# Input squares of 32 by 32 turned by VectorE in place of TensorE transposes, in a graph layer in float32

## The chip, the cores and the metric

The kernel runs on one core of one Trainium2 chip. The metric is the time of one execution on the device in microseconds (us); lower is better. The numbers before come from three timed runs and from one more execution that the profiler recorded. In the profile PE is TensorE (PEld its weight loads), DVE is VectorE, ACT is ScalarE, POOL is GpSimd and SP is SyncE, which here only issues DMAs.

## The reference, cut

There are 32 graphs of 256 nodes with 128 features each, all in float32. `x` is [32, 256, 128] and `adj` is [32, 256, 256], a symmetric matrix of zeros and ones.

```
xc     = x transposed to [128 features, 256 nodes]
h      = relu(bn1(conv1_w @ xc));  h = bn2(conv1d(h, conv2_w, 17 taps, pad 8))
x_conv = relu(h + xc)
s      = x @ w_se.T + b_se                       # 3 numbers per node
A      = exp(-|s_n - s_m|^2) * adj               # 256 x 256 per graph
x_nmp  = A @ relu(x @ w_msg.T + b_msg)
g      = GRU(input=[x_conv, x_nmp], state=x)     # gates r, z, n
x      = layernorm(x + g)
h      = (1 + eps) * x + adj @ x
out    = layernorm(x + relu(h @ W1 + b1) @ W2 + b2)
```

## The kernel before, in words

The 32 graphs are worked through in 16 pairs. A pair is one iteration of a loop written out by hand for each engine; five programs (sync, gpsimd, scalar, vector, tensor) run side by side and meet only at semaphores, so the order on an engine is the order of the code. Features lie on the partitions, and the 2 x 256 nodes of a pair are the 512 columns of most tiles. A product in float32 is made of three matmuls on a high and a low part of each operand (`x_hi`, `x_lo` and so on), which is why most copies on ACT have a subtraction on DVE behind them.

**Inputs.** `load_x` and `load_adj` bring a pair with one DMA each, in pieces of 1 KB and 2 KB, nodes on partitions. PE turns them through an identity matrix: `turn_x` (four transposes into a PSUM bank), for the pair three ahead (`head(i)`), and `turn_adj` (eight transposes into banks DA and DB). ACT copies the turned x out twice (`copy_x`: `x_hi` and `xT`), DVE makes `x_lo` (`split_x`). `mask` on DVE multiplies the turned adjacency with `expd`, `adj_diagonal` (DVE) and `adj_off_diagonal` (ACT) copy it to `adjT`, the first with 1 + eps added on the diagonal. Even and odd nodes of a graph stand apart in the columns, which the 1 KB pieces bring with them.

**The convolution** of 17 taps is done for two pairs at once (`q`), at seven points of a fast algorithm: `v_unit_first`, `v_other`, `v_differences` and `v_infinite` prepare the points `v_t` on DVE, ACT and DVE split them (`v_first`, `v_second`), PE multiplies (`point_minus`, `point_plus`, `point_infinite`), and DVE joins the products: `conv_pair` makes a sum and a difference in `m_pm`, `conv_sum` adds them with two instructions into `yc`, `conv_out_infinite` adds the last. Per two pairs that is three `conv_sum`, two of them in the even iteration and one in the odd. `conv_second` then gives `xc_lo`, which PE needs for `conv_gates`.

**The chain of one iteration.** `conv_gates` ends the reset gate; ACT's `reset_gate` gives `r_t`, DVE's `new_gate` gives `u`, ACT's `update_gate` gives `n_t`, POOL subtracts (`d`), DVE's `state_out` gives `yT`; in the next iteration PE turns it (`turn_y`), DVE takes statistics (`ln1_tiles`, `ln2_tiles`, `join_halves`), POOL takes the root (`scale_shift`) and ACT applies it (`ln1_apply`) to give `x1`. POOL then adds a bias (`add_b2`) and builds the rows for the distances (`build_lr`, 13 short instructions).

The place where DVE's part of the inputs stands in the loop:

```
                if i >= 1:
                    ins = ln1_tiles(i)
                    join_halves(i, ln_slots(i), ins)
                ...
                if head(i) is not None:
                    split_x(head(i))
                if even and i >= 1:
                    conv_pair(q, 1)
                elif ahead is not None:
                    conv_pair(ahead, 0)
                mask(i)
                adj_diagonal(i)
```

The last pair stands behind the loop, in halves of one graph.

Of the kernel before, what the change touches and what calls it, by code (L numbers as in the profile page):

```python
# [13 lines left out]
def build_program(nc, x, adj, w_se, b_se, conv1_w, bn1_g, bn1_b, bn1_m, bn1_v, conv2_w, bn2_g, bn2_b, bn2_m,  # L14
# [68 lines left out]
    x_pairs = x.rearrange("(i b) (m p) d -> i m b p d", b=BP, p=2)  # L83
    adj_pairs = adj.rearrange("(i b) (m p) c -> i m b p c", b=BP, p=2)
    out_pairs = out.rearrange("(i b) (m p) d -> i m b p d", b=BP, p=2)

    with ExitStack() as ctx:
# [314 lines left out]
        def _(sp):  # L402
            def load_x(k):
                if k >= NAT_RING:
                    sp.wait_ge(x_turned, k - NAT_RING + 1)
                sp.dma_start(x_nat[k % NAT_RING][:], x_pairs[k]).then_inc(x_loaded[k % NAT_RING], 16)

            def load_adj(i):
                if i >= 2:
                    sp.wait_ge(adj_turned, i - 1)  # L410
                sp.dma_start(adj_nat[i % 2][:], adj_pairs[i]).then_inc(adj_loaded[i % 2], 16)

            def store(i):
# [1222 lines left out]
```

## Time and profile before

| | |
|---|---|
| median of 3 timed runs | 436.55 us (434.97 to 437.92) |
| the profiled execution's own time | 435.79 us |
| its span in the trace | 434.0 us |
| PE busy in the span | 409.9 us (94%) |
| DVE busy | 339.4 us (78%) |
| ACT, POOL busy | 264.4 us (61%), 122.4 us (28%) |
| mean granted TensorE clock | 0.988 of full speed |

The profiled execution's own time is 1.8 us longer than its span. A busy share is a mean over the whole span; a stretch of two pairs (49.3 us, since the convolution joins two pairs) repeats six times in the middle, so a single such stretch shows what waits for what.

### The profile page before, as it was taken

The numbers are of one execution on the slowest core, as the hardware profiler recorded it, in microseconds if no ns is written. First come the engines' busy times: TensorE is split into PE (matmuls) and PEld (weight loads), VectorE is DVE, ScalarE is ACT, GpSimd is POOL, SyncE is SP. The second block draws the span as 40 slices with busy tenths as digits, with TensorE's granted clock in tenths as the row PEclk, the third lists the DMA queues.
The fourth block names the chain that finished last, engine by engine and source line by source line (L and its number), as shares of the span: only waits on it lengthen the run. The fifth ranks groups of instructions, "written<-read, shape, count | busy, mean of one in ns | idle before, by whom it ended". The sixth has DMA issues, their size and how long they took to land.

```text
span 434.0 us, 7275 instructions
## 1 busy us (share of the span) xinstructions
PE 409.9 (94%) x2510; PEld 362.5 (84%) x2510; DVE 339.4 (78%) x738; ACT 264.4 (61%) x505; POOL 122.4 (28%) x313
## 2 busy tenths in 40 slices
PE   7999879999999999999999999999999999999884
PEld 7899768898889888898889888888889888888653
DVE  6898857688868988688868988688877977685765
ACT  3567365566675657566675757656675755646464
POOL 5221031150505114150504214150503315150334
PEclk9999969999999999999999999999999999999998
DMA  8502001020201102020200202010010101000001
GB/s 225 200 25 75 0 26 48 2 72 26 72 26 36 62 2 72 26 72 26 72 27 25 74 2 72 26 49 26 17 57 0 61 14 51 24 2 24 2 24 48
DMA packets 14921, 19.47 MB, mean 45 GB/s; under 512 B 1011, under 2 KB 10630, under 8 KB 14758
## 3 DMA queue, kind: packets, MB, share of 16 engines
q1 hardware_dynamic: 14590, 17.77, 12.9%
q10 hardware_dynamic: 168, 1.12, 0.7%
q0 software_dynamic: 128, 0.13, 0.3%
q8 instruction: 20, 0.33, 0.3%
q14 instruction: 15, 0.12, 0.1%
HBM read 14.82 MB, written 4.19 MB: 44 GB/s over the span
## 4 chain that ended last, share of the span: by engine, by line
PE 41%; DVE 36%; ACT 10%; issue 7%; POOL 6%; DVEq 0%; POOLq 0%
PE ps L1193 6%; PE ps L1407 6%; PE ps L1195 6%; PE ps L1194 6%; POOL d L541 5%; DVE yc L911 5%; PE ps L1424 3%; ACT n_t L657 2%; DVE v_t L878 2%; DVE u L965 2%; DVE yT L975 2%; DVE d L973 2%; DVE u L968 2%; PE ps L1363 2%; PE ps L1374 2%
## 5 line engine op out<-in xcount | busy, mean ns | idle before, releaser
L1193 PE MATMUL ps<-v_hi,w_hi 128*128 128x256 f32 x272 | 82.8, 305 | 1.1 <-ACT ghn L644 0.6
L541 POOL TENSOR_TENSOR d<-xT,n_t 128x512 f32<-128x512 f32 x15 | 22.9, 1529 | 211.8 <-ACT n_t L657 211.8
L1194 PE MATMUL ps<-v_lo,w_hi 128*128 128x256 f32 x272 | 78.0, 287 | 0.0
L1195 PE MATMUL ps<-v_hi,w_lo 128*128 128x256 f32 x272 | 77.9, 286 | 0.0
L1193 PEld LDWEIGHTS ps<-v_hi,w_hi 128*128 128x128 f32 x272 | 52.0, 191 | 4.8 <-DVE v_lo L883 3.3
L1194 PEld LDWEIGHTS ps<-v_lo,w_hi 128*128 128x128 f32 x272 | 52.0, 191 | 0.5
L1195 PEld LDWEIGHTS ps<-v_hi,w_lo 128*128 128x128 f32 x272 | 52.0, 191 | 0.0
L623 ACT ACTIVATE v_hi<-v_t 128x552 fp32r<-128x552 f32 (+1 forms) x32 | 19.4, 606 | 24.4 <-DVE v_t L849 22.2
L604 ACT ACTIVATE expd<-ps 128x1024 f32<-128x1024 f32 x16 | 16.4, 1024 | 28.7 <-PE ps L1363 28.7
L911 DVE SCALAR_TENSOR_TENSOR yc<-m_pm,ls,yc 128x512 f32<-128x512 f32 x48 | 33.7, 743 | 0.0
L1465 PE MATMUL ps<-gin,hidden 128*128 128x128 f32 x256 | 31.2, 275 | 0.9 <-ACT hidden L683 0.9
L1465 PEld LDWEIGHTS ps<-gin,hidden 128*128 128x128 f32 x256 | 30.0, 192 | 1.9 <-issue 1.7
L1407 PE MATMUL ps<-amask,msg 128*128 128x256 f32 x128 | 30.3, 379 | 0.0
L1407 PE MATMUL ps<-adjT,x 128*128 128x256 f32 x128 | 30.2, 379 | 0.0
L883 DVE TENSOR_TENSOR v_lo<-v_t,v_hi 128x552 fp32r<-128x552 f32 (+1 forms) x32 | 21.1, 659 | 10.7 <-ACT v_hi L623 10.6
L965 DVE SCALAR_TENSOR_TENSOR u<-r_t,ghn 128x512 f32<-128x512 f32 x16 | 11.1, 696 | 22.8 <-ACT r_t L649 22.8
L513 POOL TENSOR_TENSOR rstd<-var,minus_half 128x8 f32<-128x8 f32 (+2 forms) x20 | 27.9, 1395 | 0.0
L664 ACT ACTIVATE x<-ps,shift,rstd 128x128 f32<-128x128 f32 x64 | 24.2, 461 | 5.2 <-POOL shift L515 5.1
L1407 PEld LDWEIGHTS ps<-adjT,x 128*128 128x128 f32 x128 | 24.2, 190 | 3.3
L1407 PEld LDWEIGHTS ps<-amask,msg 128*128 128x128 f32 x128 | 23.6, 189 | 3.5 <-issue 0.4
L691 ACT ACTIVATE late<-late,shift,rstd 128x128 f32<-128x128 f32 x60 | 24.7, 487 | 0.2 <-POOL shift L515 0.2
L521 POOL TENSOR_TENSOR late<-x,b_row 128x512 f32<-128x512 f32 (+1 forms) x17 | 22.5, 1327 | 5.5 <-ACT x L664 3.8
(192 smaller groups left out, 1080.1 us busy)
## 6 DMA issues: line engine op xcount, KB each, us to landing
adj_nat<-in_adj_dram SPq DMA_DIRECT2D x16, 512.0 KB, 3.4
x_nat<-in_x_dram SPq DMA_DIRECT2D x16, 256.0 KB, 2.7
out_dram<-late SPq DMA_DIRECT2D x15, 256.0 KB, 2.1
late<-in_L_gnn_conv_w_dram ACTq DMA_DIRECT2D x1, 1088.0 KB, 5.5
ih_nat<-in_L_gnn_w_ih_dram SPq DMA_DIRECT2D x1, 384.0 KB, 6.1
gin<-in_L_gnn_W_dram SPq DMA_DIRECT2D x2, 128.0 KB, 5.7
out_dram<-late SPq DMA_DIRECT2D x2, 128.0 KB, 1.7
hh_nat<-in_L_gnn_w_hh_dram SPq DMA_DIRECT2D x1, 192.0 KB, 7.2
```

The costliest lines, as they stand in the source:

```text
L513: pool.tensor_tensor(rstd[:, slots], var[:, slots], minus_half[:, slots], ALU.pow).then_inc(ln_rstd, 1)
L521: pool.tensor_tensor(x1b[:, ts], x1[:, ts], b2_row[:].unsqueeze(1).to_broadcast([P, 2 * piece[1], D]), ALU.add)\
L541: pool.tensor_tensor(d[:], xT[i % T_RING][:], n_t[:], ALU.subtract).then_inc(d_ready, 1)
L664: ins = act.activation(x1[:, t, :], ps[:, bank, t * P:(t + 1) * P], ACT.Identity, bias=shift[:, t:t + 1], scale=rstd[:, t:t + 1])
L691: ins = act.activation(out_tile(i)[:, t, :], y2[:, t, :], ACT.Identity, bias=shift[:, TILES + t:TILES + t + 1], scale=rstd[:, TILES + t:TI ...
L883: dve.tensor_tensor(v_lo[:, vs, :], v_t[:, vs, :], v_hi[:, vs, :].bitcast(F32), ALU.subtract)\
L911: ins = dve.scalar_tensor_tensor(sums(q, p1), pm, ls[:, p1, a:a + 1], sums(q, p1), ALU.mult, ALU.add)
L1193: pe.matmul(dst, w_hi[:, block_, :], moving_hi, start=start, stop=False)
L1194: pe.matmul(dst, w_hi[:, block_, :], moving_lo, start=False, stop=False)
L1195: return pe.matmul(dst, w_lo[:, block_, :], moving_hi, start=False, stop=stop)
L1407: ins = pe.matmul(ps[:, bank, k * N:(k + 1) * N], stationary[:, 2 * k + t, :], moving[:, k, t * N:(t + 1) * N], start=(t == 0), stop=(t == 1))
L1465: ins = pe.matmul(ps[:, bank, t * P:(t + 1) * P], hidden[:, h, t * P:(t + 1) * P], gin2[:, h, :], start=(h == 0), stop=(h == 1))
```

## The change

x and adj are loaded so that squares of 32 nodes by 32 columns stand in place, four DMAs per pair for x and eight for adj, each on 32 partitions and in pieces of 128 bytes. DVE turns each square with one instruction for the pair's x (512 columns) and one for its adj (1024 columns). The transposes on PE, the second copy of x and the copy of the off-diagonal adj on ACT go away; `xT` and `adjT` are written by DVE, and `x_lo`, `mask` and `adj_diagonal` read them from SBUF instead of PSUM. Nodes stand in natural order in all tiles, so `m_pm` is now contiguous, and `conv_sum` reads and writes `yc` at a step of 4 columns where it was 2. The store has pieces of 512 bytes where it had 1 KB. For the last pair the statistics use `bn_aggr`, DVE applies them, r, z and u are made in halves, and one of the two relus of a half is DVE's. The subtraction `d` of the last pair stands on DVE, as before.

```diff
-    x_pairs = x.rearrange("(i b) (m p) d -> i m b p d", b=BP, p=2)
-    adj_pairs = adj.rearrange("(i b) (m p) c -> i m b p c", b=BP, p=2)
-    out_pairs = out.rearrange("(i b) (m p) d -> i m b p d", b=BP, p=2)
+    x_squares = x.rearrange("(i b) (r n) (k c) -> i k n (b r) c", b=BP, n=SQ, c=SQ)
+    adj_squares = adj.rearrange("(i b) (r n) (t k c) -> i k n b t r c", b=BP, n=SQ, t=2, c=SQ)
+    out_pairs = out.rearrange("(i b) (t m) d -> i m b t d", b=BP, t=2)
...
             def load_x(k):
                 if k >= NAT_RING:
                     sp.wait_ge(x_turned, k - NAT_RING + 1)
-                sp.dma_start(x_nat[k % NAT_RING][:], x_pairs[k]).then_inc(x_loaded[k % NAT_RING], 16)
+                for at in range(P // SQ):
+                    dst = x_sq[k % NAT_RING][at * SQ:(at + 1) * SQ].rearrange("n (r c) -> n r c", c=SQ)
+                    sp.dma_start(dst, x_squares[k, at]).then_inc(x_loaded[k % NAT_RING], 16)
...
             def copy_x(k):
-                bank = turn_bank(k)
                 act.wait_ge(x_turned, k + 1)
-                act.activation(x_hi[k % RING][:], ps[:, bank, :], ACT.Copy).then_inc(x_hi_ready, 1)
-                act.activation(xT[k % T_RING][:], ps[:, bank, :], ACT.Copy).then_inc(xT_ready, 1)
+                act.activation(x_hi[k % RING][:], xT[k % T_RING][:], ACT.Copy).then_inc(x_hi_ready, 1)
...
-            def adj_off_diagonal(i):
-
-                act.wait_ge(adj_diag_ready, i + 1)
-                if i >= 2:
-                    act.wait_ge(agg_done, i - 1)
-                act.activation(adjT[i % 2][:, :, P:3 * P], ps[:, DA:DB + 1, P:3 * P], ACT.Copy)\
-                    .then_inc(adj_off_ready, 1)
...
+            def turn_x(k):
+                dve.wait_ge(x_loaded[k % NAT_RING], 16 * (P // SQ) * (k // NAT_RING + 1))
+                dve.transpose(xT[k % T_RING][:], x_sq[k % NAT_RING][:]).then_inc(x_turned, 1)
+
             def split_x(k):
-
-                dve.wait_ge(xT_ready, k + 1)
-                dve.tensor_tensor(x_lo[k % RING][:], ps[:, turn_bank(k), :], x_hi[k % RING][:].bitcast(F32),
+                dve.wait_ge(x_hi_ready, k + 1)
+                dve.tensor_tensor(x_lo[k % RING][:], xT[k % T_RING][:], x_hi[k % RING][:].bitcast(F32),
                                   ALU.subtract).then_inc(x_ready, 1)
...
-                return yc[q % 2][:].rearrange("c k (g j s) -> c (k g) j s", g=2 * BP, s=2)[:, :, :, p1]
+                return yc[q % 2][:].rearrange("c k (m e s) -> c e s (k m)", e=2, s=2)[:, p1]
...
-                dve.scalar_tensor_tensor(m_pm[:, :, 0, :], m_min, -1.0 / ALPHAS[a], m_plus, ALU.mult, ALU.add)
-                dve.scalar_tensor_tensor(m_pm[:, :, 1, :], m_plus, ALPHAS[a], m_min, ALU.mult, ALU.add)\
+                dve.scalar_tensor_tensor(m_pm[:, 0, :], m_minus[:], -1.0 / ALPHAS[a], m_plus, ALU.mult, ALU.add)
+                dve.scalar_tensor_tensor(m_pm[:, 1, :], m_plus, ALPHAS[a], m_minus[:], ALU.mult, ALU.add)\
                     .then_inc(pm_ready, 1)
...
+            def turn_adj(i):
+                dve.wait_ge(adj_loaded[i % 2], 16 * (P // SQ) * BP * (i // 2 + 1))
+                if i < 2:
+
+                    dve.wait_ge(u_ready, 3)
+                else:
+                    dve.wait_ge(agg_done, i - 1)
+                dve.transpose(adjT[i % 2][:].rearrange("c b n -> c (b n)"),
+                              adj_sq[i % 2][:].rearrange("c b t n -> c (b t n)")).then_inc(adj_turned, 1)
+
             def mask(i):
                 dve.wait_ge(adj_turned, i + 1)
                 dve.wait_ge(exp_ready, i + 1)
-                dve.tensor_tensor(amask[:], ps[:, DA:DB + 1, :], expd[:], ALU.mult).then_inc(amask_ready, 1)
+                if i >= 1:
+                    dve.wait_ge(xn_done, i)
+                dve.tensor_tensor(amask[:], adjT[i % 2][:], expd[:], ALU.mult).then_inc(amask_ready, 1)
...
                 if i >= 1:
                     ins = ln1_tiles(i)
                     join_halves(i, ln_slots(i), ins)
+                if head(i) is not None:
+                    turn_x(head(i))
+                turn_adj(i)
...
             last = PAIRS - 1
             conv_second(last)
+            turn_adj(last)
             state_out(last - 1)
...
+            def tail_apply(n, piece, dst, src):
+                dve.wait_ge(tail_rstd, n)
+                for t in tile_range(piece):
+                    ins = dve.tensor_scalar(dst[:, t, :], src(t), moments[:, t, 0:1], rstd[:, t:t + 1],
+                                            ALU.subtract, ALU.mult)
+                return ins
```

On DVE, in iteration 2 (an even one), from the end of the layer norm's statistics (`var`) to the sums of the convolution, there stood:

```order
L1003 SCALAR_TENSOR_TENSOR var<-sq,var 128x8
L830 TENSOR_TENSOR x_lo<-ps,x_hi 128x512
L898 SCALAR_TENSOR_TENSOR m_pm<-m_minus,ps 128x4x64
L899 SCALAR_TENSOR_TENSOR m_pm<-ps,m_minus 128x4x64
L947 TENSOR_TENSOR amask<-ps,expd 128x1024
L954 TENSOR_TENSOR adjT<-ps,diag 128x2x2x128
L875 SCALAR_TENSOR_TENSOR v_t<-g 128x276
L878 TENSOR_TENSOR v_t<-v_t,g 128x276
L911 SCALAR_TENSOR_TENSOR yc<-m_pm,ls,yc 128x512 x2
```

At the same place on DVE after the change:

```order
L1031 SCALAR_TENSOR_TENSOR var<-sq,var 128x8
L845 STREAM_TRANSPOSE xT<-x_sq 128x512
L968 STREAM_TRANSPOSE adjT<-adj_sq 128x1024
L849 TENSOR_TENSOR x_lo<-xT,x_hi 128x512
L916 SCALAR_TENSOR_TENSOR m_pm<-m_minus,ps 128x256
L917 SCALAR_TENSOR_TENSOR m_pm<-ps,m_minus 128x256
L976 TENSOR_TENSOR amask<-adjT,expd 128x1024
L983 TENSOR_TENSOR adjT<-adjT,diag 128x2x2x128
L894 SCALAR_TENSOR_TENSOR v_t<-g 128x276
L897 TENSOR_TENSOR v_t<-v_t,g 128x276
L928 SCALAR_TENSOR_TENSOR yc<-m_pm,ls,yc 128x2x256 x2
```

Two transposes stand between the statistics and everything that DVE does afterwards in the iteration; the sums have another shape, and the rest keeps its order.

On PE, in the same iteration, behind the turned state (`yT`) and the distances (`right`, `left`), there stood:

```order
L1424 MATMUL ps<-ident,yT 128x128 x4
L1363 MATMUL ps<-right,left 128x256 x4
L1290 MATMUL ps<-ident,x_nat 128x128 x4
L1193 MATMUL ps<-v_hi,w_hi 128x256
L1194 MATMUL ps<-v_lo,w_hi 128x256
```

At the same place on PE after the change:

```order
L1470 MATMUL ps<-ident,yT 128x128 x4
L1419 MATMUL ps<-right,left 128x256 x4
L1269 MATMUL ps<-v_hi,w_hi 128x256
L1270 MATMUL ps<-v_lo,w_hi 128x256
L1271 MATMUL ps<-v_hi,w_lo 128x256
```

The four transposes of x are gone, and 15 matmuls later the eight of adj too.

On SP the first DMAs were:

```order
L406 DMA x_nat<-in_x_dram 128x2x256
L419 DMA conv_nat<-in_L_gnn_conv_w_dram 128x128
L421 DMA vecs<-in_L_gnn_bn_v_dram 1x128
L421 DMA vecs<-in_L_gnn_bn_g_dram 1x128
L421 DMA vecs<-in_L_gnn_bn_b_dram 1x128
L421 DMA vecs<-in_L_gnn_bn_m_dram 1x128
L406 DMA x_nat<-in_x_dram 128x2x256
```

On SP after the change they are:

```order
L410 DMA x_sq<-in_x_dram 32x16x32 x4
L426 DMA conv_nat<-in_L_gnn_conv_w_dram 128x128
L428 DMA vecs<-in_L_gnn_bn_v_dram 1x128
L428 DMA vecs<-in_L_gnn_bn_g_dram 1x128
L428 DMA vecs<-in_L_gnn_bn_b_dram 1x128
L428 DMA vecs<-in_L_gnn_bn_m_dram 1x128
L410 DMA x_sq<-in_x_dram 32x16x32 x4
```

The order of the queue is the same, and each load of x is now four DMAs of 512 pieces of 32 numbers.

## Rows read from the trace of the kernel before

**Rows 1.** Windows, two pairs: length; PE, PEld, DVE, ACT, POOL busy; PEclk; DMA.
```profile
151.56:200.85 49.29, 48.30 (x303) 42.93 (x303) 40.06 (x85) 32.02 (x62) 13.97 (x34) 1.00 0.14 43
```

**Rows 2.** Timeline of PE, iteration 5: start us, length, line, instruction, idle before it.
```profile
160.14 0.66 PE L1424 MATMUL ps<-ident,yT 128*128 128x128 f32 x4 [0.85 <-DVE yT L975]
...
161.39 0.66 PE L1290 MATMUL ps<-ident,x_nat 128*128 128x128 f32 x4
161.80 0.37 PE L1193 MATMUL ps<-v_hi,w_hi 128*128 128x256 f32 x1
...
163.72 1.12 PE L1374 MATMUL ps<-ident,adj_nat 128*128 128x128 f32 x8
164.60 0.48 PE L1193 MATMUL ps<-x_hi,w_hi 128*128 128x512 f32 x1
...
166.75 1.89 PE L1407 MATMUL ps<-amask,msg 128*128 128x256 f32 x8
...
171.11 0.36 PE L1193 MATMUL ps<-v_hi,w_hi 128*128 128x256 f32 x1
```

**Rows 3.** Timeline of DVE, iteration 5: idle time before it and its releaser in brackets.
```profile
162.33 0.17 DVE L1003 SCALAR_TENSOR_TENSOR var<-sq,var 128x8 f32<-128x8 f32 x1
163.53 0.69 DVE L830 TENSOR_TENSOR x_lo<-ps,x_hi 128x512 fp32r<-128x512 f32 x1 [1.04 <-ACT xT L565]
164.14 0.41 DVE L898 SCALAR_TENSOR_TENSOR m_pm<-m_minus,ps 128x256 f32<-128x256 f32 x1
...
164.88 1.22 DVE L947 TENSOR_TENSOR amask<-ps,expd 128x1024 f32<-128x1024 f32 x1
166.02 0.68 DVE L954 TENSOR_TENSOR adjT<-ps,diag 128x512 f32<-128x512 f32 x1
...
169.93 0.73 DVE L883 TENSOR_TENSOR v_lo<-v_t,v_hi 128x552 fp32r<-128x552 f32 x1 [0.73 <-ACT v_hi L623]
...
178.13 0.69 DVE L965 SCALAR_TENSOR_TENSOR u<-r_t,ghn 128x512 f32<-128x512 f32 x1 [2.55 <-ACT r_t L649]
```

**Rows 4.** Timeline of DVE, end of iteration 4 and middle of iteration 6.
```profile
154.96 0.68 DVE L965 SCALAR_TENSOR_TENSOR u<-r_t,ghn 128x512 f32<-128x512 f32 x1
...
191.01 1.67 DVE L878 TENSOR_TENSOR v_t<-v_t,g 128x276 f32<-128x276 f32 x1
...
200.24 0.69 DVE L924 SCALAR_TENSOR_TENSOR xc_lo<-yc,xc_hi 128x512 fp32r<-128x512 f32 x1 [0.70 <-ACT xc_hi L636]
```

**Rows 5.** Timeline of POOL: first row of build_lr in iteration 5, add_b2 in iteration 6.
```profile
164.46 0.20 POOL L487 TENSOR_TENSOR s_sq<-s_nat 128x12 f32<-128x12 f32 x1
...
190.54 1.61 POOL L521 TENSOR_TENSOR late<-x,b_row 128x512 f32<-128x512 f32 x1 [0.29 <-ACT x L664]
```

**Rows 6.** Groups by line, whole span: xcount, busy us, mean ns, idle before.
```profile
L911 DVE SCALAR_TENSOR_TENSOR yc<-m_pm,ls,yc 128x512 f32<-128x512 f32 x48 | 33.7, 743 | 0.0
...
L849 DVE SCALAR_TENSOR_TENSOR v_t<-ev 128x276 f32<-128x276 f32 x24 | 10.5, 438 | 0.0
...
L875 DVE SCALAR_TENSOR_TENSOR v_t<-g 128x276 f32<-128x276 f32 x8 | 5.2, 652 | 0.0
...
L1022 DVE TENSOR_SCALAR u<-ident 128x128 f32<-128x128 f32 x2 | 0.3, 212 | 0.0
```

**Rows 7.** SP's DMA queue in 112:116, 115:120, 13:14, 15:16: packets, MB, busy share of 16 engines.
```profile
q1 hardware_dynamic: 272, 0.26, 26.8%
...
q1 hardware_dynamic: 277, 0.53, 33.9%
...
q1 hardware_dynamic: 413, 0.37, 107.0%
...
q1 hardware_dynamic: 258, 0.39, 104.9%
```

**Rows 8.** Timeline of DVE, iteration 0: x_lo of the fourth pair.
```profile
36.75 0.69 DVE L830 TENSOR_TENSOR x_lo<-ps,x_hi 128x512 fp32r<-128x512 f32 x1 [0.42 <-ACT xT L565]
```

**Rows 9.** Timeline of DVE, last pair: the last output.
```profile
431.20 0.60 DVE L1186 TENSOR_SCALAR late<-g,rstd,shift 128x128 f32<-128x128 f32 x2 [1.08 <-POOL shift L515]
```

More of the change, by code:

```diff
@@ L135, in build_program @@
         zeros = sb("zeros", [P, TILES, 6])
-        x_nat = [sb(f"x_nat{k}", [P, BP, 2, D]) for k in range(NAT_RING)]
-        adj_nat = [sb(f"adj_nat{k}", [P, BP, 2, N]) for k in range(2)]
+        x_sq = [sb(f"x_sq{k}", [P, T]) for k in range(NAT_RING)]
+        adj_sq = [sb(f"adj_sq{k}", [P, BP, 2, N]) for k in range(2)]
         xT = [sb(f"xT{k}", [P, T]) for k in range(T_RING)]
@@ L1147, in _, with tail_variance @@
             conv_second(last)
+            turn_adj(last)
             state_out(last - 1)
-            ln2_tiles(last - 1)
-            ins = ln1_tiles(last)
+            def tail_variance(n, piece, tile, eps):
+                ts = tiles_of(piece)
+                for t in tile_range(piece):
+                    ins = dve.bn_stats(st[:, t, :], tile(t))
+                ins.then_inc(tail_stats, 1)
+                dve.wait_ge(tail_stats, n)
+                for t in tile_range(piece):
+                    ins = dve.bn_aggr(moments[:, t, :], st[:, t, :])
+                ins.then_inc(tail_moments, 1)
+                dve.wait_ge(tail_moments, n)
+                dve.tensor_scalar(moments[:, ts, 1], moments[:, ts, 1], eps, None, ALU.add).then_inc(tail_var, 1)
@@ L1456, in plain_hidden, with out_tiles @@
                           start=True, stop=True).then_inc((hidden0_done, hidden1_done)[h], 1)
+            def out_tiles(bank, tiles):
+                for t in tiles:
+                    for h in range(2):
+                        ins = pe.matmul(ps[:, bank, t * P:(t + 1) * P], hidden[:, h, t * P:(t + 1) * P],
+                                        gin2[:, h, :], start=(h == 0), stop=(h == 1))
+                return ins
             def gin_out(n, piece=WHOLE):
-                bank = out_bank(piece)
                 pe.wait_ge(hidden_ready, n)
@@ L1462, in gin_out @@
                     pe.wait_ge(h_ready, n)
[L1463 to L1467 removed]
+                if piece != WHOLE:
+                    pe.wait_ge(tail_hidden_ready, n - PAIRS + 1)
+                out_tiles(out_bank(piece), tile_range(piece)).then_inc(gin_done, 1)
             pe.wait_ge(ident_ready, 1)
@@ L1515, in _ @@
                     point_minus(ahead, 0)
+                if i == 1:
+                    point_plus(ahead, 0)
                 if i >= 1:
@@ L1521, in _ @@
                 distances(i)
-                if head(i) is not None:
-                    turn_x(head(i))
                 if i == 0:
@@ L1529, in _ @@
                     point_minus(q, 2)
-                elif ahead is not None:
+                elif ahead is not None and i > 1:
                     point_plus(ahead, 0)
-                turn_adj(i)
                 x_gates(i)
@@ L1579, in _ @@
             turn_y(last)
-            turn_adj(last)
             pe.wait_ge(xc_ready, PAIRS)
```

317 lines of the change are left out of this document (157 added, 160 removed).

## The prediction

> **What bounds the kernel now.** I read the windows first, for one stretch of two pairs, because a mean over the span mixes the setup with the steady state. In 49.29 us PE is busy for 48.30 at the full granted clock and DVE for 40.06 [rows 1]; taken alone this says that PE is the bound and that DVE has 9.2 us to give. Then I read the timelines, which say where those 9.2 us lie. In iteration 5 the largest piece is 2.55 us in front of `u`, waiting for `r_t` [rows 3], and that is behind everything that PE needs from DVE in that iteration. In the even iteration `u` starts with no idle time ahead of it [rows 4]; between `x_lo` and `xc_lo` the only bracket is the 0.70 us in front of `xc_lo`, a round trip through ACT that starts and ends on DVE. The same shows from the other side: the one wait of PE in the stretch, 0.85 us, is for `yT` of DVE, at the end of the even iteration [rows 2]. So two chains are tight at once: DVE's in the even iterations, PE's in the odd ones. PE's 94% does not show that.
>
> **What PE and ACT lose.** The four transposes of x move the next instruction from 161.39 to 161.80 (0.41 us), the eight of adj from 163.72 to 164.60 (0.88) [rows 2]: 1.29 us per iteration. None of it shortens the loop by itself: what comes next on PE needs `amask`, `v_lo` and `xc_lo` from DVE. It only lets PE be there earlier, and I count it at nothing, with the rival below for the case that it counts in full. ACT's two copies are off both chains: ACT is busy for 32.02 of 49.29 us [rows 1].
>
> **The transposes on DVE.** No row shows one. `x_lo` (512 columns) takes 0.69 us and `mask` (1024) 1.22, which is 1.04 ns per column over 0.16 us fixed; the next instruction starts after 0.61 and 1.14 us [rows 3]. From below, the copy of `ident` with one input takes 212 ns for 128 columns [rows 6], or 0.41 ns per column: 0.29 + 0.50 = 0.79 us for both. From above, the stepped addition takes 652 ns for 276 columns [rows 6], 1.78 ns per column: 0.99 + 1.90 = 2.9 us. A transpose has one input and one output without steps, but writes across partitions, so I take the middle, 0.61 + 1.14 = 1.75 us. They stand where DVE now idles for 1.04 us for ACT's copy [rows 3], so all behind is later by 0.71 us.
> In the **odd** iteration that nearly vanishes: `amask` is done at 166.02 + 0.08 = 166.10 and PE takes it at 166.75 [rows 2, 3], 0.65 us of room, so 0.06 stays; `v_lo` (done at 170.66, used from 171.11) and the 2.55 us before `u` absorb the rest. In the **even** one the chain on DVE has no such room: +0.71.
>
> **The sums at a step of 4.** Unstepped or paired inputs of 276 columns take 438 ns, inputs at a step of 4 take 652; `conv_sum` at a step of 2 takes 743 ns for 512 [rows 6]. At 1.78 ns per column plus 0.16 us it would be 1.07: +0.33 each. The lower bound is nothing, if a step on `yc` alone costs less than on both inputs; the upper is a doubling, +0.74. I take 0.33, from the row with the same step. The even iteration has four of them and `conv_out_infinite` with half the columns (+0.16): 1.48 us, all ahead of `xc_lo`. The odd has two, with the room before `u` behind them: 0.
>
> **Per two pairs** that is 0.71 + 1.48 + 0.06 = 2.25. Six even iterations (2 to 12) give 6 x 2.19 = 13.1, seven odd ones 0.4, iteration 14 without a transpose of x 1.6: together **+15.1**.
>
> **Ports.** `x_lo`, `mask` and `adj_diagonal` had one input in PSUM and now have both in SBUF. What that can cost shows in iteration 6: `v_t` takes 1.67 us from 191.01 while POOL's `add_b2` runs from 190.54 to 192.15 [rows 4, 5]; 276 columns at that step otherwise take 0.65, so DVE stood still until POOL had finished. Beside the three instructions run POOL's short ones of 0.20 us [rows 5]. One such wait in each of 13 iterations is +2.6; the bounds are 0 and 1.0 per iteration.
> The Trainium skill ("SBUF — State Buffer", section "SBUF: two separate sides") says that a DVE instruction with two SBUF inputs and a GpSimd one that reads SBUF exclude each other for a whole instruction; the 1.67 us agree. By that rule POOL also waits for the 1.14 us of `mask`, which delays `add_b2` but nobody who needs it soon; the sum stays.
>
> **Loads.** One pair of x is now 2048 pieces of 128 bytes, 128 for each of the 16 DMA engines, and adj 4096, 256 each. In the lone loads 272 packets took 26.8% of 16 x 4 us, 63 ns each for 0.96 KB, and 277 took 33.9% of 16 x 5 us, 98 ns for 1.9 KB [rows 7]: a line through both gives 33 ns for 128 bytes. Where the queue is full (413 packets of 0.9 KB in 107% of 1 us, 41 ns; 258 of 1.5 KB in 104.9%, 65 ns [rows 7]) it gives 12. So a pair's 384 packets take 4.6 to 12.7 us of an iteration of some 25: hidden. SP issues twelve DMAs where it issued two; it does nothing else.
> At the **start** it shows. The first x is ahead of everything in the queue with 112 more packets per engine: 1.3 to 3.7 us, I take 1.5, since other queues run beside it. The transposes of the second and third pair stand among DVE's setup work (2 x 0.61 = +1.2), six stepped sums belong to the first pairs (+2.0), and I take +0.7 for the first transposes of iteration 0 as elsewhere: **+5.4**. The fourth x, now behind 1024 packets per engine (12 to 34 us, and I add 7 for the weights on the queue and the flight), is turned for `x_lo` at 36.75 [rows 8]: 0, at most +4.
>
> **End.** `turn_adj` for the last pair stands in front of the state of pair 14: +1.14. The two last layer norms lose POOL's shift, for which the last output waits 1.08 us [rows 9]: -2.2. For the gates in halves and the split relu I take -0.5, half a wait like that. Together **-1.6** (bounds -4 and +1.5).
>
> **Sum.** 435.8 of the profiled execution (1.8 over its span, 0.8 under the median of the runs) + 15.1 + 2.6 + 5.4 - 1.6 = **457 us**. With free stepped sums 7 x 1.48 + 2.0 = 12.4 go, which leaves 445; with the upper bound of the transposes, 1.15 us more in 13 iterations, it is 472, and with half of the upper bound of the ports 476. Its own range is 442 to 476.
>
> **Rivals.**
> - PE alone is the bound, and DVE's additions find room in its 9.2 us. Then 16 x 1.29 = 20.6 come off: 435.8 - 20.6 - 1.6 = 414. The 48.30 of 49.29 us speak for it. Against it, DVE would be busy for 40.1 + 3.5 + 2.1 = 45.7 of 46.7 us, and its round trips through ACT and POOL alone need more than the 1.0 left. Chance 0.13.
> - The transposes run at the rate of the one-input copy (0.79 us, inside the 1.04) and the steps cost nothing more. Then neither chain changes: 435.8 + 5.4 - 2.7 - 1.6, and little for the ports: 437. Chance 0.17.
> - A piece of 128 bytes costs far more than the line says. At 62 ns, what a piece of 1 KB takes now, the fourth x lands at 1024 x 0.062 + 7 = 71 us where 37 is needed: 457 + 34 = 491. In the steady state 384 x 0.062 = 23.8 us would still fit. No row has pieces so small. Chance 0.12. The Trainium skill ("DMA: Bandwidth & Descriptors", Specifications) speaks for this one: under 512 bytes a DMA does not run at line rate, because it reads, modifies and writes. No row here shows it, and the store's pieces of 512 bytes are not under it.
> The forecast keeps 0.58.
>
> **How the numbers follow.** The range of 430 to 482 takes in the forecast, the second rival and the lower half of the third; the first rival and the rest of the third stay out, 0.19. This kernel tells 1% (4.4 us) from no change. Faster: the first rival and the low edge of the second, 0.14. Same: the rest of the second, 0.16, and a little of the forecast, 0.01. Slower: 0.69.
>
> **What would show it.** Two pairs should take about 52 us instead of 49.3, with PE idle for some 5 of them, in waits for `yT`, `xc_lo` and, in odd iterations, `amask`. The transposes should last 0.69 and 1.22 us, `conv_sum` 1.07; the idle time before `x_lo` should be gone and DVE busy for some 46 us. `u` of the odd iteration should still wait about 2.5 us. If the stepped sums stay at 0.74, the forecast falls by 12 us; if PE's busy time fills the stretch again at 46.7, the first rival is right; if DVE waits for `x_sq` or `adj_sq` after the setup, the third.

## The result and the profile after

The changed kernel takes 452.42 us (median of 4 runs, 451.73 to 454.43), the kernel before 437.1 (434.97 to 437.92). The ratio is 1.0366, with an interval of 1.0315 to 1.0417: slower by 15.3 us. The forecast was 457 us. The profiled execution of the changed kernel has a span of 452.6 us, 18.6 more than before. It is the slowest of the four runs, 2.0 us above their median, and that of the kernel before is 1.3 us below its median: this is why the traces differ by 18.6 us and the medians by 15.3.

The first part of the page shows nothing of why: PE is busy for 4.3 us less, DVE for 45.0 us more, and POOL, of which no work was changed until the last pair, for 56.7 us more.

```profile
PE 405.6 (90%) x2318; PEld 348.7 (77%) x2318; DVE 384.4 (85%) x777; ACT 241.1 (53%) x447; POOL 179.1 (40%) x306
```

The reading starts with `u`, which ends every iteration. First DVE's timeline of the kernel before, with the `u` that are not among the rows above (iterations 0, 6 and 14):

```profile
54.15 0.69 DVE L965 SCALAR_TENSOR_TENSOR u<-r_t,ghn 128x512 f32<-128x512 f32 x1
...
204.25 0.68 DVE L965 SCALAR_TENSOR_TENSOR u<-r_t,ghn 128x512 f32<-128x512 f32 x1
...
399.27 0.69 DVE L965 SCALAR_TENSOR_TENSOR u<-r_t,ghn 128x512 f32<-128x512 f32 x1 [2.94 <-ACT r_t L649]
```

The same of the changed kernel (iterations 0, 3, 4, 5, 6, 8 and 14):

```profile
61.67 0.69 DVE L994 SCALAR_TENSOR_TENSOR u<-r_t,ghn 128x512 f32<-128x512 f32 x1
...
137.50 0.69 DVE L994 SCALAR_TENSOR_TENSOR u<-r_t,ghn 128x512 f32<-128x512 f32 x1 [1.67 <-ACT r_t L657]
...
165.21 0.69 DVE L994 SCALAR_TENSOR_TENSOR u<-r_t,ghn 128x512 f32<-128x512 f32 x1
...
188.51 0.69 DVE L994 SCALAR_TENSOR_TENSOR u<-r_t,ghn 128x512 f32<-128x512 f32 x1 [1.68 <-ACT r_t L657]
...
217.24 0.69 DVE L994 SCALAR_TENSOR_TENSOR u<-r_t,ghn 128x512 f32<-128x512 f32 x1
...
268.25 0.68 DVE L994 SCALAR_TENSOR_TENSOR u<-r_t,ghn 128x512 f32<-128x512 f32 x1
...
418.11 0.69 DVE L994 SCALAR_TENSOR_TENSOR u<-r_t,ghn 128x512 f32<-128x512 f32 x1 [2.94 <-ACT r_t L657]
```

These split the 18.6 us: 7.5 before the `u` of iteration 0, 11.3 from there to that of iteration 14 (356.44 us against 345.12), and -0.2 behind it (34.49 against 34.73). In the steady state the odd iteration takes 23.30 us (165.21 to 188.51) where it took 23.17 [rows 3, 4], the even one 27.71 (137.50 to 165.21) where it took 26.12. So the loss lies in the even iterations, and two pairs take 51.0 us (217.24 to 268.25) in place of 49.3. One stretch takes 52.03, from 165.21 to 217.24.

DVE in iteration 6, an even one, of the kernel before, from `var` on:

```profile
186.02 0.17 DVE L1003 SCALAR_TENSOR_TENSOR var<-sq,var 128x8 f32<-128x8 f32 x1
187.23 0.69 DVE L830 TENSOR_TENSOR x_lo<-ps,x_hi 128x512 fp32r<-128x512 f32 x1 [1.04 <-ACT xT L565]
...
192.62 1.40 DVE L911 SCALAR_TENSOR_TENSOR yc<-m_pm,ls,yc 128x512 f32<-128x512 f32 x2
193.94 0.43 DVE L883 TENSOR_TENSOR v_lo<-v_t,v_hi 128x276 fp32r<-128x276 f32 x1
```

The same iteration of the changed kernel, in the stretch of 52.03 us:

```profile
196.39 0.17 DVE L1031 SCALAR_TENSOR_TENSOR var<-sq,var 128x8 f32<-128x8 f32 x1
196.48 0.70 DVE L845 STREAM_TRANSPOSE xT<-x_sq 128x512 f32<-128x512 f32 x1
197.10 1.20 DVE L968 STREAM_TRANSPOSE adjT<-adj_sq 128x1024 f32<-128x1024 f32 x1
198.23 0.65 DVE L849 TENSOR_TENSOR x_lo<-xT,x_hi 128x512 fp32r<-128x512 f32 x1
...
202.07 0.67 DVE L897 TENSOR_TENSOR v_t<-v_t,g 128x276 f32<-128x276 f32 x1
202.65 2.24 DVE L928 SCALAR_TENSOR_TENSOR yc<-m_pm,ls,yc 128x512 f32<-128x512 f32 x2
204.79 0.46 DVE L902 TENSOR_TENSOR v_lo<-v_t,v_hi 128x276 fp32r<-128x276 f32 x1
...
205.92 1.86 DVE L876 TENSOR_TENSOR ev<-ev,hs 128x552 f32<-128x552 f32 x1
```

The transposes take about 1 ns per column (0.70 us for 512, 1.20 for 1024) and leave no idle time before `x_lo`. Two sums take 2.14 us (202.65 to 204.79), 1.07 each, where they took 1.32 (192.62 to 193.94), 0.66 each. The stall of `v_t` is gone, 0.67 us in place of 1.67 [rows 4]; in this one stretch it stands at `ev` instead, which takes 1.86 us where it takes 0.77 in the other even iterations.

### The profile page after: what moved, and what is told of

It reads as the page before. It is cut to its first block, busy times and chain, and to the rows that moved or that the text cites. A ratio compares the mean times of both kernels' runs of the same rounds, so it can differ in the third digit from the quotient of the medians.

```text
span 452.6 us, 6970 instructions
## 1 busy us (share of the span) xinstructions
PE 405.6 (90%) x2318; PEld 348.7 (77%) x2318; DVE 384.4 (85%) x777; ACT 241.1 (53%) x447; POOL 179.1 (40%) x306
## 3 DMA queue, kind: packets, MB, share of 16 engines
q1 hardware_dynamic: 111358, 17.78, 21.5%
q10 hardware_dynamic: 168, 1.12, 0.7%
## 4 chain that ended last, share of the span: by engine, by line
DVE 48%; PE 31%; ACT 7%; issue 7%; POOL 5%; DMA 1%; DVEq 0%; SPq 0%; POOLq 0%
DVE yc L928 8%; PE ps L1269 7%; PE ps L1453 6%; PE ps L1270 6%; PE ps L1271 6%; POOL d L544 5%; DVE amask L976 2%; DVE yT L1004 2%; DVE d L1002 2%; ACT n_t L663 2%; DVE g L879 2%; DVE u L994 2%; DVE u L997 2%; DVE adjT L968 2%; DVE st L1011 2%
## 5 line engine op out<-in xcount | busy, mean ns | idle before, releaser
L1271 PE MATMUL ps<-v_hi,w_lo 128*128 128x256 f32 x272 | 80.7, 297 | 0.0
L1270 PE MATMUL ps<-v_lo,w_hi 128*128 128x256 f32 x272 | 80.6, 296 | 0.0
L1270 PEld LDWEIGHTS ps<-v_lo,w_hi 128*128 128x128 f32 x272 | 54.5, 200 | 0.5
L1271 PEld LDWEIGHTS ps<-v_hi,w_lo 128*128 128x128 f32 x272 | 54.7, 201 | 0.0
L928 DVE SCALAR_TENSOR_TENSOR yc<-m_pm,ls,yc 128x512 f32<-128x512 f32 x48 | 53.7, 1165 | 0.0
L902 DVE TENSOR_TENSOR v_lo<-v_t,v_hi 128x552 fp32r<-128x552 f32 (+1 forms) x32 | 25.8, 807 | 10.5 <-ACT v_hi L631 10.2
L1453 PEld LDWEIGHTS ps<-amask,msg 128*128 128x128 f32 x128 | 24.4, 198 | 7.7 <-issue 4.6
L518 POOL TENSOR_TENSOR neg_mean<-mean,minus_half 128x8 f32<-128x8 f32 (+1 forms) x16 | 3.2, 203 | 55.1 <-DVE var L1028 55.1
L1269 PE MATMUL ps<-xc_hi,w_hi 128*128 128x512 f32 x48 | 20.0, 417 | 5.1 <-DVE xc_lo L941 5.1
L520 POOL TENSOR_TENSOR rstd<-var,minus_half 128x8 f32<-128x8 f32 (+1 forms) x16 | 24.5, 1530 | 0.0
L686 ACT ACTIVATE x<-ps,shift,rstd 128x128 f32<-128x128 f32 x56 | 21.0, 459 | 5.3 <-POOL shift L522 5.3
```

The lines of the kernel that those rows point to most:

```text
L520: pool.tensor_tensor(rstd[:, slots], var[:, slots], minus_half[:, slots], ALU.pow).then_inc(ln_rstd, 1)
L686: ins = act.activation(x1[:, t, :], ps[:, bank, t * P:(t + 1) * P], ACT.Identity, bias=shift[:, t:t + 1], scale=rstd[:, t:t + 1])
L902: dve.tensor_tensor(v_lo[:, vs, :], v_t[:, vs, :], v_hi[:, vs, :].bitcast(F32), ALU.subtract)\
L928: ins = dve.scalar_tensor_tensor(sums(q, p1), m_pm[:], ls[:, p1, a:a + 1], sums(q, p1), ALU.mult, ALU.add)
L1269: pe.matmul(dst, w_hi[:, block_, :], moving_hi, start=start, stop=False)
L1270: pe.matmul(dst, w_hi[:, block_, :], moving_lo, start=False, stop=False)
```

## The experiments

**The sums alone.** `sums` and `conv_out_infinite` get the views of the kernel before:

```diff
-                return yc[q % 2][:].rearrange("c k (m e s) -> c e s (k m)", e=2, s=2)[:, p1]
+                return yc[q % 2][:].rearrange("c k (g j s) -> c (k g) j s", g=2 * BP, s=2)[:, :, :, p1]
```

> The changed kernel, but conv_sum and conv_out_infinite work on yc at a step of 2 columns as the kernel before did (the products land in other columns than they should, so the output is not the reference's; the instructions, sizes and waits are the same). Theory 1 (DVE's chain in the even iterations sets the time, and two thirds of what it gained are the stepped sums: 4 x 0.41 + 0.2 us per even iteration in the trace): two pairs fall from 51.0 to about 49.2 us, the start by about 2 us, the whole from 452.6 to about 438 us; if the stall of v_t behind POOL's add_b2 comes back (1.0 us per even iteration), to about 445. Rival 2 (PE and its clock set the time, the sums are beside it): under 2 us less. Rival 3 (the small pieces of the loads set it): no change.

Measured: 441.18 us, ratio 1.0100 (1.0076 to 1.0123); two pairs 50.1 us, `u` of iteration 0 at 59.19, 2.5 us sooner. The answer lies between the two figures of theory 1, and DVE's timeline of the even iteration shows why: the sums are short again, and a stall is back, at `ev`, in every stretch.

```profile
198.23 1.41 DVE L928 SCALAR_TENSOR_TENSOR yc<-m_pm,ls,yc 128x512 f32<-128x512 f32 x2
200.67 1.68 DVE L876 TENSOR_TENSOR ev<-ev,hs 128x552 f32<-128x552 f32 x1
```

**The pieces of the loads alone.** One DMA per pair, in rows:

```diff
-                for at in range(P // SQ):
-                    dst = x_sq[k % NAT_RING][at * SQ:(at + 1) * SQ].rearrange("n (r c) -> n r c", c=SQ)
-                    sp.dma_start(dst, x_squares[k, at]).then_inc(x_loaded[k % NAT_RING], 16)
+                dst = x_sq[k % NAT_RING][:].rearrange("m (b f) -> m b f", b=BP)
+                sp.dma_start(dst, x_rows[k]).then_inc(x_loaded[k % NAT_RING], 16)
```

> The changed kernel, but x and adj are loaded as in the kernel before, one DMA per pair in pieces of 1 KB and 2 KB, into the same tiles (so the squares hold other numbers and the output is not the reference's; the work is the same). Theory 1: nothing changes in the steady state (two pairs stay at 51.0 us), the first transposes come about 1.5 us sooner and u of iteration 0 between 1.5 and 4 us sooner: 449 to 451 us. Rival 3 (the small pieces cost in every pair): two pairs fall towards 49.3 us and the whole to about 437 us.

Measured: 454.36 us, ratio 1.0391 (1.0361 to 1.0421), no faster than the changed kernel; two pairs take 51.0 us as there (115.08 to 166.08). The first transpose starts at 7.95 us instead of 8.41, but `u` of iteration 0 at 61.70, so the gain at the start that theory 1 gave to the loads isn't there. Rival 3 falls altogether. The third part of the page gives packets, MB and busy share of the queue, first before, then after the change: 0.215 x 16 x 452.6 us over 111358 packets is 14 ns each, a mean over the queue, of which 98304 packets (16 x 6144) are pieces of 128 bytes.

```profile
q1 hardware_dynamic: 14590, 17.77, 12.9%
...
q1 hardware_dynamic: 111358, 17.78, 21.5%
```

**PE's work put back.** Twelve transposes of `ident` ahead of the gates of x:

```diff
+                for t in range(12):
+                    pe.transpose(ps[:, GNH, (t % TILES) * P:(t % TILES + 1) * P], ident[:], ident[:])
                 gate_product(GNH, FROM_X, GATE_N, hi, lo, True, True).then_inc(xgate_done, 1)
```

> The changed kernel with twelve transposes of the identity put back on PE in each iteration, in front of the gates of x, into a bank that is overwritten right after (1.29 us of work at the full clock that nobody needs). Theory 1: the even iterations hide it, since PE waits there for m_minus and xc_lo; in the odd ones PE's room in front of amask is about 0.9 us at the full clock and about nothing where the clock is at half, so 0.4 to 1.3 us per two pairs are added: 455 to 462 us. Rival 2 (PE is the bound all along): 15 x 1.29 = 19 us more, 472 us. Rival 4 (PE's time is free everywhere): no change.

Measured: 456.88 us, ratio 1.0447 (1.0399 to 1.0494), within theory 1's range. Four odd iterations of it, as windows of 23.3 to 24.4 us; the second and the fourth have a lower granted clock (the last columns are the clock, the DMA share and GB/s):

```profile
113.58:136.90 23.32, 22.07 (x136) 19.16 (x135) 19.62 (x41) 14.43 (x28) 9.34 (x17) 1.00 0.26 46
...
165.61:189.93 24.32, 23.20 (x136) 20.78 (x135) 19.63 (x42) 14.61 (x28) 9.30 (x17) 0.93 0.24 44
...
218.66:241.97 23.31, 22.07 (x135) 19.14 (x135) 19.60 (x42) 14.43 (x28) 9.34 (x17) 1.00 0.26 47
...
270.73:295.12 24.39, 23.28 (x136) 20.85 (x135) 19.56 (x41) 14.55 (x28) 9.32 (x17) 0.93 0.25 44
```

At the full clock the extra 1.29 us cost nothing (23.32 against 23.30); where the clock falls, 1.0 us. Part of the 4.5 us is not PE's own time: the even iterations from 136.90, 189.93, 241.97 and 295.12 take 28.7 us, with `ev` at 1.86 in all four, where the profiled run of the changed kernel has one such iteration.

**The transposes moved.** Those of the even iterations go in front of `u` of the odd one ahead:

```diff
+                if not even and i + 1 < PAIRS - 1:
+                    if head(i + 1) is not None:
+                        turn_x(head(i + 1))
+                    turn_adj(i + 1)
                 new_gate(i)
```

> The changed kernel, but the two transposes of each even iteration from 2 on stand in the odd iteration ahead of it, in front of u, where DVE waits 1.67 us for r_t. Theory 1: the even iteration loses 1.75 us of DVE's chain and gets back some 0.4 us of idle time in front of x_lo (x_hi comes from ACT behind expd), the odd one grows by about 0.1: two pairs at about 49.8 us, the whole at about 444 us. Rival 2 (PE and its clock): no change of more than 2 us.

Measured: 444.81 us, ratio 1.0175 (1.0151 to 1.0199); two pairs 49.9 us. DVE's timeline shows the 0.4 us that come back as 0.58:

```profile
194.76 0.69 DVE L849 TENSOR_TENSOR x_lo<-xT,x_hi 128x512 fp32r<-128x512 f32 x1 [0.58 <-ACT x_hi L582]
```

**The stall taken away.** The kernel of the first experiment, without POOL's `add_b2`:

```diff
-                pool.tensor_tensor(x1b, x1[:], b2_row[:].unsqueeze(1).to_broadcast([P, TILES, D]), ALU.add)\
-                    .then_inc(x1b_ready, 1)
+                pool.tensor_copy(x1b[:, 0, 0:1], x1[:, 0, 0:1]).then_inc(x1b_ready, 1)
```

> The kernel with the sums back at a step of 2 (its output is not the reference's), and POOL's add_b2 cut to one element in all pairs but the last, so that the bias b2 is left out there. In the run with the step of 2 alone two pairs took 50.1 us, not 49.2, and ev of the even iteration took 1.68 us where it takes 0.73. Theory 1 (what the sums gave is given back by DVE's wait behind add_b2 at a port of SBUF): two pairs fall by 1.0 to 49.1 us, the whole to about 434 us. Rival 5 (the 0.9 us are a new bound of PE, and the long ev only fills DVE's time): two pairs stay at 50.1 and the whole at 441 us.

Measured: 433.44 us, ratio 0.9923 (0.9895 to 0.9951); two pairs 48.8 us, 1.3 less than with the sums alone and a little more than theory 1 asked for: 0.93 go in the even iteration (26.80 to 25.87) and 0.38 in the odd one (23.31 to 22.93). The bound of rival 5 isn't there.

**The sums without any step, computing everything.** `yc` in four rows:

```diff
-                return yc[q % 2][:].rearrange("c k (m e s) -> c e s (k m)", e=2, s=2)[:, p1]
+                return yc[q % 2][:, 2 * p1:2 * p1 + 2, :]
...
+                if source == FROM_CONV:
+                    dst = dst.rearrange("c (m p) -> c m p", p=4)
+                    hi, lo = (tile.rearrange("c (p m) -> c m p", p=4) for tile in (hi, lo))
```

> The whole computation, with yc kept as four rows of columns, so that conv_sum and conv_out_infinite read and write without a step; instead ACT reads xT and PE reads xc_hi and xc_lo out of order (128 columns apart) and writes its sums at a step of 4 in PSUM. Theory 1: as with the step of 2, two pairs at about 50.1 us and the whole at about 441 us, two thirds of the loss. If PE reads or writes spaced columns at half the rate, nine matmuls of 512 columns cost 2.1 us more per iteration, two pairs take about 54 us and the whole 470 us.

In the kernel that ran, PE's output in PSUM is in order, and only its reads are spaced; the expectation is wrong in that clause. Measured: 447.65 us, ratio 1.0246 (1.0225 to 1.0268); two pairs 50.7 us. Theory 1 missed by nearly 7 us. Spaced reading cost something, though nowhere double: PE's matmuls follow each other after 0.27 us instead of 0.235, and ACT's read of `xT` at a step of 4 takes 1.23 us where it took 0.72. The even iteration is 0.45 us longer than in the first experiment (27.25 against 26.80), and the trace shows a stall there: `s_nat` waits 0.34 us for PE, so that `v_lo` starts behind POOL's `d` (187.20 against 187.00) and takes 1.67 us instead of 0.72. PE's and ACT's timelines:

```profile
183.22 0.44 PE L1274 MATMUL ps<-xc_lo,w_hi 128*128 128x512 f32 x1
183.49 0.44 PE L1275 MATMUL ps<-xc_hi,w_lo 128*128 128x512 f32 x1
```

```profile
178.92 1.23 ACT L600 ACTIVATE yc<-xT,bn_shift 128x512 f32<-128x512 f32 x1
```

**Combined.** The last kernel with the transposes moved, and with `turn_adj` of the last pair in front of `u` of pair 14:

```diff
+                if i == PAIRS - 2:
+                    turn_adj(PAIRS - 1)
                 new_gate(i)
```

> The whole computation: yc in four rows as in the run before this one, the transposes of the even iterations in front of u of the odd ones, and the last pair's adj transposed in front of u of pair 14 where DVE waits 2.94 us (it stood on the path at the end with 1.16 us). Theory 1: the savings add, since all three lie on DVE's chain: two pairs at 48.0 to 48.9 us, the end 1.1 us shorter, the whole 430 to 435 us, under the kernel before. Rival 2 (PE and its clock become the bound): two pairs at 49.3 us or more, the whole at 437 us or more.

Measured: 434.24 us, ratio 0.9912 (0.9877 to 0.9947); two pairs 48.7 us. The savings more than add: 4.8 and 7.6 us by themselves and 1.1 at the end (33.4 us behind `u` of iteration 14 where it was 34.5), 18.2 together. The rest lies in the even iteration, where `ev` takes 0.77 us in place of the 1.69 of the run before this one. The traces of DVE and POOL show why the stall doesn't fall on it: `add_b2` runs beside `xn_lo` and `h_lo`, which read PSUM and keep their 0.68 us. Another stall is left, that of `v_lo` behind `d`:

```profile
184.35 1.66 DVE L904 TENSOR_TENSOR v_lo<-v_t,v_hi 128x552 fp32r<-128x552 f32 x1
```

```profile
184.14 1.28 POOL L544 TENSOR_TENSOR d<-xT,n_t 128x512 f32<-128x512 f32 x1 [10.15 <-ACT n_t L665]
...
199.12 1.30 POOL L527 TENSOR_TENSOR late<-x,b_row 128x512 f32<-128x512 f32 x1
```

**Without transposing adj.** The combined kernel, with the load below; the edit also puts the first two loads of adj behind those of x, and each later one behind a store:

```diff
+                sp.dma_start(adjT[i % 2][:].rearrange("c b (t n) -> c b t n", t=2), adj_rows[i])\
+                    .then_inc(adj_loaded[i % 2], 16)
```

> The combined kernel, but adj goes straight into adjT in rows of 1 KB without any transpose, which is right only because adj is symmetric. Theory 1: the odd iteration, in which PE waits for amask, gets rid of 1.14 us on DVE, of which PE takes at most the 0.9 us it waits there, and the start 1.1 us: two pairs 0.5 to 1.0 us under the combined kernel, the whole 5 to 8 us under it. Rival 2: PE has become the bound of the odd iteration, and under 2 us go.

Measured: 429.06 us, ratio 0.9819 (0.9791 to 0.9847), 5.2 us under the combined kernel. But only 0.3 us are in two pairs (48.4); `u` of iteration 0 comes 3.6 us sooner (57.64 against 61.28). Of these, 1.9 have come by the time DVE waits for `w_hi` in iteration 0, where its first transpose starts 0.9 us sooner and `turn_adj` is missing; 1.7 are that wait, 1.56 us in place of 3.26. The total was right, its place mostly not: in the steady state rival 2 is the better reading, as PE is busy for 46.90 of 48.38 us.

**xc in order again.** PE reads plainly, ACT and DVE write at a step:

```diff
-                dve.scalar_tensor_tensor(xc_lo[:].rearrange("c (p m) -> c p m", p=4),
+                dve.scalar_tensor_tensor(xc_lo[:].rearrange("c (m p) -> c p m", p=4),
```

> The combined kernel, the whole computation, but PE reads xc_hi and xc_lo in order again; ACT and DVE write them at a step of 4 instead. In the combined kernel PE's matmuls of conv_gates follow each other after 0.27 us instead of 0.235 (9 x 0.04 = 0.36 us per iteration). Theory 1: the odd iteration, where PE is now the bound, gets its 0.36 us back, the even one pays 0.45 us for xc_lo at a step of 4 on DVE's chain: two pairs within 0.2 us of the 48.7 us, the whole within 3 us of 434 us. Rival 2 (PE is the bound in both): two pairs 0.7 us shorter, the whole 5 us.

Measured: 437.43 us, ratio 0.9993 (0.9969 to 1.0017); two pairs 49.0 us. Slower by 3.2 us than combined, just over what theory 1 allowed: `xc_lo` takes 1.12 us, and `xc_hi` on ACT 1.13 instead of 0.63, which I hadn't counted. Both lie on the chain of the even iteration. It grows by only 0.43 us (25.27 to 25.70), because the stall of `v_lo` behind `d` is gone (0.73 us).

**The stall in the kernel before.** One wait on POOL:

```diff
                 if i >= 1:
+                    if i + 1 < PAIRS:
+                        pool.wait_ge(u_done, i + 1)
                     add_b2(i)
```

> The kernel before the change, the whole computation, with one wait added on POOL: add_b2 waits until DVE has issued u, so that it runs beside DVE's instructions that read PSUM. Theory 1 (the stall of v_t behind add_b2, 1.0 us in each even iteration, lies on DVE's chain there and is the 1.0 us that the change got back by chance of time): two pairs fall from 49.3 to about 48.4 us and the whole by 5 to 7 us, to about 430 us. Rival 2 (PE, busy for 48.3 of 49.3 us, is the bound of the kernel before): under 2 us go.

Measured: 432.41 us, ratio 0.9885 (0.9854 to 0.9915); two pairs 48.6 us. `v_t` takes 0.66 us. The whole falls by 4.4 us, more than rival 2 allows and short of the 5 to 7 of theory 1. Of the 1.0 us of the stall 0.37 come off the even iteration (26.12 to 25.75), since DVE now waits for `h_hi` there. Another 0.29 come off the odd one (23.17 to 22.88), where `ev` had stood behind `add_b2` too, at 1.75 us, and takes 0.72 now. This kernel computes everything and is faster than the kernel before; from the combined kernel it can't be told apart (0.9885 and 0.9912, with intervals that overlap). The wait for `h_hi`, and the sequence of `u` on DVE and `add_b2` on POOL:

```profile
194.62 0.69 DVE L1010 TENSOR_TENSOR h_lo<-ps,h_hi 128x512 fp32r<-128x512 f32 x1 [0.55 <-ACT h_hi L672]
```

```profile
153.30 0.68 DVE L967 SCALAR_TENSOR_TENSOR u<-r_t,ghn 128x512 f32<-128x512 f32 x1
```

```profile
154.07 1.28 POOL L521 TENSOR_TENSOR late<-x,b_row 128x512 f32<-128x512 f32 x1 [14.41 <-DVE u L967]
155.61 1.29 POOL L543 TENSOR_TENSOR d<-xT,n_t 128x512 f32<-128x512 f32 x1 [0.26 <-ACT n_t L659]
```

## Why the prediction was right, step by step

**The bound.** It held that DVE's chain in the even iterations sets the time and that the odd ones have room. The 0.13 us of the odd iteration against the 1.6 of the even one show it, and the move of the transposes from one to the other (1.1 us off two pairs, nothing else changed) tests it by itself.

**The transposes.** 0.70 and 1.20 us against 0.69 and 1.22. From the start of `var` to that of `x_lo` the even iteration grows by 0.63 us (196.39 to 198.23 against 186.02 to 187.23), 0.71 were taken.

**The stepped sums.** 1.07 us each, as taken; but before, the next one started after 0.66 and not after the 0.743 that the row of the group shows, because an instruction's duration holds some 0.08 us that overlap with the next. So the difference is 0.41 each and 1.80 us in the even iteration (0.82, 0.78 and 0.20 at `conv_out_infinite`), where 1.48 were taken. The first experiment takes them away; what it then misses of theory 1's 49.2 us, 0.9, the run without `add_b2` finds at POOL.

**The ports** are the step that failed, in sign. I took a wait of 0.2 us in each iteration, +2.6 in all. What came is that the stall of `v_t`, 1.0 us on the chain of each even iteration, went away in all stretches but one; the 1.6 us of the even iteration are 0.63 + 1.80 + some 0.1 in small differences elsewhere, less 1.0. `mask`, `adj_diagonal` and `x_lo`, which were to pay, take 1.21, 0.75 and 0.65 us where they took 1.22, 0.68 and 0.69. I had the 1.67 us in the rows and used them as a price for others, without asking whether they would stay. The odd iteration has such a stall too, at `ev` before (1.75 us for 0.72) and at `v_lo` now (1.47 for 0.73), and most of it lies in the room before `u`, which waits 1.68 us there where about 2.5 were forecast. POOL's timeline of the changed kernel shows where the waits are now. Rows of 0.20 us [rows 5] last until DVE's instruction with two inputs in SBUF is through, so that `add_b2` starts at 205.92, against 190.54 before, 9.5 us behind `var` in place of 4.5:

```profile
199.49 1.26 POOL L499 TENSOR_TENSOR lr<-s_nat,lr 128x12 fp32r<-128x12 f32 x1
...
202.78 1.15 POOL L508 TENSOR_TENSOR lr<-lr,zeros 128x24 fp32r<-128x24 f32 x1
...
204.91 1.04 POOL L512 TENSOR_SCALAR lr<-lr 128x12 fp32r<-128x12 f32 x2
205.92 1.27 POOL L527 TENSOR_TENSOR late<-x,b_row 128x512 f32<-128x512 f32 x1
```

That agrees with the Trainium skill ("SBUF — State Buffer", section "SBUF: two separate sides"), by which the two exclude each other for a whole instruction. Which of them waits is decided by a few tenths of a microsecond of timing. In iteration 6 `ev` and `add_b2` both stand at 205.92, and `ev` waits (1.86 us); in iteration 4 `ev` starts first, and `add_b2` waits:

```profile
154.95 0.77 DVE L876 TENSOR_TENSOR ev<-ev,hs 128x552 f32<-128x552 f32 x1
```

```profile
155.10 1.77 POOL L527 TENSOR_TENSOR late<-x,b_row 128x512 f32<-128x512 f32 x1
```

**The start** was given 5.4 us and took 7.5. The loads, 1.5 of it, cost nothing by the end of iteration 0 (second experiment); the sums took 2.5 for 2.0. Four transposes of x (0.62 each) and one of adj (1.13) stand on DVE ahead of that `u`, 3.6 us for the 1.9 taken: I had left out the first x's and most of iteration 0's. Part of them stands in idle time: the first two sums of iteration 0 start 3.74 us later (45.19 against 41.45), of which 0.84 are the stepped sums ahead of them, so that the transposes cost 2.9. Then comes a term that the prediction lacks: DVE waits 2.0 us for `w_hi`, the high part of a weight, where it didn't wait before. DVE at that place, first before, then after the change, then PE's wait and its window from 40 to 46 in the changed kernel:

```profile
42.89 1.16 DVE L836 TENSOR_TENSOR w_lo<-ps,w_hi 128x512 fp32r<-128x512 f32 x2
...
49.42 1.16 DVE L855 TENSOR_TENSOR w_lo<-ps,w_hi 128x512 fp32r<-128x512 f32 x2 [2.01 <-ACT w_hi L720]
```

```profile
41.06 0.58 PE L1269 MATMUL ps<-v_hi,w_hi 128*128 128x256 f32 x1 [2.38 <-DVE w_lo L855]
```

```profile
40.00:46.00 6.00, 4.94 (x19) 4.65 (x20) 5.86 (x10) 0.59 (x2) 0.00 (x0) 0.50 0.63 100
```

PE waits 2.38 us for `w_lo`, and its granted clock is 0.50 in this window, where it was 1.00 before. How much of the 2.0 us is the clock and how much the wait ahead of it, no run separates. With the sums (2.5 by the first experiment, 2.6 by these rows) that makes up the 7.5.

**The end** was given -1.6 and took -0.2. `turn_adj` of the last pair stood on the path as forecast, and the combined kernel, which moves it, ends 1.1 us sooner; the gain of the shorter layer norms was oversized, by how much for each was not tried.

**The sum**, against spans: the loop was given 15.1 + 2.6 = 17.7 us and took 11.3, the start two more, the end 1.4 more. Errors of size cancel in part: that the total came so near is luck, while the chain on DVE and the cost of its two new terms were read from rows and held.

**The rivals.** That PE alone is the bound fell: its time came back nowhere. That small pieces cost more than the line fell too, at 14 ns each, between the 12 and 33 taken. The rule of the Trainium skill ("DMA: Bandwidth & Descriptors", Specifications) that spoke for it, that under 512 bytes a DMA doesn't run at line rate, isn't refuted by that: while busy, an engine of the queue moves 11.4 GB/s (17.78 MB in 0.215 x 16 x 452.6 us) where it moved 19.8. But the queue is busy for 21.5% only, and the kernel with pieces of 1 KB took no less time. That the steps are free fell with the first experiment.

## What to carry to other kernels

An engine with 20% idle time can be the bound, if its idle time lies in one half of a period and the work is added in the other: look at where it idles and who waits for it at the end of each stretch, not at its share. A stall in the old profile is part of its time: ask whether it stays before any cost is added to it. Work moved off the busiest engine can't pay while another engine's chain feeds it too late. Here it hardly paid after that either: the combined kernel (434.24 us) is no faster than the kernel before with one wait on POOL added (432.41), and only the one that drops the transposes of adj altogether is (429.06). The same transposes placed where DVE waited anyway cost little.

## What the runs showed of the hardware

**The clock.** PE waits 1.13 us for `yT` at the end of the even iteration, 0.85 before [rows 2]. In several stretches its matmuls of 256 columns then follow each other after 0.21 us in place of 0.12, for 15 of them. PE's timeline of the changed kernel:

```profile
273.43 0.66 PE L1470 MATMUL ps<-ident,yT 128*128 128x128 f32 x4 [1.13 <-DVE yT L1004]
274.01 0.73 PE L1419 MATMUL ps<-right,left 24*128 24x256 f32 x4
274.68 0.41 PE L1269 MATMUL ps<-v_hi,w_hi 128*128 128x256 f32 x1
274.90 0.40 PE L1270 MATMUL ps<-v_lo,w_hi 128*128 128x256 f32 x1
```

Windows of the same, 2 us each, and one from the odd iteration of another stretch:

```profile
276.30:278.30 2.00, 2.00 (x10) 1.91 (x9) 1.93 (x4) 1.25 (x3) 1.92 (x4) 0.50 0.32 52
278.30:280.30 2.00, 2.00 (x10) 1.50 (x9) 1.97 (x4) 1.41 (x4) 1.92 (x7) 1.00 0.66 106
```

```profile
225.00:227.00 2.00, 2.00 (x13) 1.55 (x11) 2.00 (x3) 1.16 (x2) 1.92 (x2) 1.00 0.21 34
```

The granted clock is 0.50 of full speed there, the lower of the two levels, 1.2 GHz. That takes 15 x 0.09 = 1.4 us, about the 1.29 that PE had been relieved of in this iteration. In the stretch from 217.24 the clock stays at 1.00, PE waits 0.9 us for `amask` instead, and two pairs take the same 51.0 us: in the loop the fall by itself costs nothing, it only eats the room. It costs 1.0 us once the room is filled, as the third experiment shows, and in the setup it may have a part in the 2.0 us of the start. Why the clock falls in some stretches and not in others after the same wait, no run here tells.

**Spaced columns** cost PE 15% (reads 128 columns apart: 0.27 us from one matmul to the next for 0.235), ACT and DVE 0.4 to 0.5 us per 512 columns at a step of 4. A step of 2 cost DVE nothing: from two sums to the next instruction it takes 1.33 us in the first experiment, at a step of 2, and as much in the run without any step.
